# Graph attention on one core: the last two steps aggregate ahead of the logits, and the results leave by halves

### Which function is being tuned?

```python
h = relu(layernorm(x))
h_src, h_dst = (h @ W_src.T).reshape(n, H, D), (h @ W_dst.T).reshape(n, H, D)
e_src, e_dst = (einsum('nhd,hd->nh', t, a) for t, a in ((h_src, attn_src), (h_dst, attn_dst)))
a = edge_softmax(leaky_relu(e_src[src] + e_dst[dst]), dst, n)
h_neigh = segment_sum(a[:, :, None] * h_src[src], dst)
h_edge = (X_edge @ W_edge.T).reshape(-1, H, D)
e_edge = einsum('ehd,hd->eh', h_edge, attn_edge)
a2 = edge_softmax(leaky_relu(e_edge + e_dst[dst]), dst, n)
out = x + (h_dst + h_neigh + segment_sum(a2[:, :, None] * h_edge, dst)).reshape(n, H * D)
```

### What was edited?

In the last two steps (`near_end`) TensorE sums the preceding chunk before it turns the logits: all 16 tiles in step 47, 12 of 16 in step 48, where the last four follow the logits. ScalarE copies the windows out at the start of these steps, and VectorE divides and finishes the chunk two back at their start instead of between the links. The windows of chunks 47 and 48 are divided, finished and stored one by one (`part`), with buffers in a part of `xe` that is free by then; those of chunk 47 inside the softmax of step 48. In the last chunk the two tiles of padding are left out of transposes, projections, copies, messages and sums (`real`).

```diff
+        end_buffer = xe[:, (chunks - 3) % BUFS, :, :]
+        part_rows, part_own, part_other = (end_buffer[:, 4 * k:4 * k + 4, :] for k in range(3))
+        part_divisors = below
         turn_ps = [ps(f"turn_ps{i}") for i in range(2)]
...
             return TILES if not (isinstance(c, int) and c == chunks - 1) else -(-edges // P) - (chunks - 1) * TILES
+        def real(c, some):
+            return [t for t in some if t < gathers(c)]
+        def packs_of(c):
+            return [real(c, p) for p in packs if real(c, p)]
+        def near_end(c):
+            return isinstance(c, int) and c >= chunks - 2
+        def last_one(c):
+            return isinstance(c, int) and c == chunks - 1
...
             over(sp, chunks, BUFS, step)
-            store_windows(chunks - 2)
-            store_windows(chunks - 1)
+            for k in range(4):
+                u = 2 * (chunks - 2) + k
+                sp.wait_ge(S["part_ready"], k + 1)
+                first = sp.value_load(hm_i[0:1, 0, u:u + 1], min_val=0, max_val=nodes)
+                sp.wait_ge(S["windows_out"], u * 16)
+                sp.dma_start(out[bass.ds(first, P), :], part_rows[:, k, :]).then_inc(S["windows_out"], 16)
             sp.wait_ge(S["windows_out"], 16 * halves)
...
                 pe.wait_ge(S["hot_ready"], 2 * c + m // (quads // 2) + 1)
-                for j in range(4):
+                for j in range(len(real(c, range(4 * m, 4 * m + 4)))):
                     last = pe.transpose(turn_ps[m % 2][:, j * P:(j + 1) * P], hot[:, q, 4 * m + j, :], ident[:, :])
...
                     pe.wait_ge(S["parts_ready"], c + 1)
-                for j, t in enumerate(packs[n]):
+                for j, t in enumerate(real(c, packs[n])):
                     o = j * HROW
...
-                for n in range(len(packs)):
+                for n in range(len(packs_of(c))):
                     project(c, i, q, n)
...
                     wait(pe, S["agg_out"], u - 1)
-                for t in range(s * HALF + t0, s * HALF + t1):
+                for t in real(d, range(s * HALF + t0, s * HALF + t1)):
                     pe.matmul(agg_ps[s][:, 0:G * GC], hot[:, q, t, :], msg[:, t, :, :].rearrange("p g k -> p (g k)"),
...
                 after = ahead(c, i, q, 1)
+                if near_end(c):
+                    sums_of(0, 0, HALF)
+                    sums_of(1, 0, HALF // 2)
+                    if not last_one(c):
+                        sums_of(1, HALF // 2, HALF)
+                    turn_logits(c)
+                    if last_one(c):
+                        sums_of(1, HALF // 2, HALF)
+                    gather_ends(c)
+                    if after:
+                        turn(*after, 0)
+                    spread_starts(c)
+                    if after:
+                        turn(*after, 1)
+                    turn_weights(c)
+                    if after:
+                        front_rest(*after)
+                    return
                 sums_of(0, 0, 4)
...
                 wait(act, S["proj_ready"], c * len(packs))
-                act.activation(turned[:, 4 * m:4 * m + 4, :], turn_ps[m % 2][:, :].rearrange("p (a f) -> p a f", a=4),
+                n = len(real(c, range(4 * m, 4 * m + 4)))
+                act.activation(turned[:, 4 * m:4 * m + n, :], turn_ps[m % 2][:, 0:n * P].rearrange("p (a f) -> p a f", a=n),
                                ACT.Copy).then_inc(S["turned_out"], 1)
...
                 act.wait_ge(S["proj_ready"], c * len(packs) + n + 1)
-                act.activation(he[:, q, packs[n][0]:packs[n][-1] + 1, :],
-                               proj_ps[n % 2][:, 0:len(packs[n]) * HROW].rearrange("p (a f) -> p a f", f=HROW), ACT.Copy
+                some = real(c, packs[n])
+                act.activation(he[:, q, some[0]:some[-1] + 1, :],
+                               proj_ps[n % 2][:, 0:len(some) * HROW].rearrange("p (a f) -> p a f", f=HROW), ACT.Copy
                                ).then_inc(S["he_ready"], 1)
             def front_rest(c, i, q):
-                for n in range(len(packs)):
+                for n in range(len(packs_of(c))):
                     he_copy(c, i, q, n)
...
                 act.wait_ge(S["agg_done"], u + 1)
-                wait(act, S["result_ready"], d)
+                if last_one(d):
+                    act.wait_ge(S["part_ready"], s + 1)
+                else:
+                    wait(act, S["result_ready"], d)
                 act.activation(agg_sb[:, s, :], agg_ps[s][:, 0:G * GC], ACT.Copy).then_inc(S["agg_out"], 1)
...
                 after = ahead(c, i, q, 1)
+                if near_end(c):
+                    for s in range(2):
+                        window_out(c - 1, s)
                 if after:
...
                 for s in range(2):
-                    if not (isinstance(c, int) and c == 0):
+                    if not (isinstance(c, int) and c == 0) and not near_end(c):
                         window_out(c - 1, s)
...
+            def part(d, s):
+                k = 2 * (d - chunks + 2) + s
+                q = d % BUFS
+                def link(ins, step):
+                    ins.then_inc(S["part_link"], 1)
+                    v.wait_ge(S["part_link"], 4 * k + step)
+                v.wait_ge(S["agg_out"], 2 * d + s + 1)
+                window_sums = agg_sb[:, s, :].rearrange("p (g k) -> p g k", k=GC)
+                share = part_divisors[:, s, :]
+                link(v.tensor_scalar(share, window_sums[:, :, DH], 0.5, None, ALU.max), 1)
+                link(v.reciprocal(share, share), 2)
+                for g0, out_rows in ((0, part_own[:, k, :]), (HEADS, part_other[:, k, :])):
+                    last = v.tensor_tensor(out_rows.rearrange("p (g k) -> p g k", k=DH), window_sums[:, g0:g0 + HEADS, 0:DH],
+                                           bc(share[:, g0:g0 + HEADS], 2, DH), ALU.mult)
+                link(last, 3)
+                v.wait_ge(base_in[q], 32 * (d // BUFS + 1))
+                link(v.tensor_tensor(part_own[:, k, :], base_rows[:, q, s, :], part_own[:, k, :], ALU.add), 4)
+                v.tensor_tensor(part_rows[:, k, :], part_other[:, k, :], part_own[:, k, :], ALU.add
+                                ).then_inc(S["part_ready"], 1)
             links = 9
...
                 done = [0]
-                windows_before = not (isinstance(d, int) and d < 2)
+                windows_before = not (isinstance(d, int) and d < 2) and not near_end(d)
+                if near_end(d):
+                    v.wait_ge(S["msg_ready"], 2 * d)
+                    divide(d - 2)
+                    finish(d - 2, i + (q - 2) // BUFS, (q - 2) % BUFS)
...
                 v.wait_ge(gather_sem[q], 16 * (TILES * i + gathers(d)))
-                v.wait_ge(S["he_ready"], (d + 1) * len(packs))
+                v.wait_ge(S["he_ready"], d * len(packs) + len(packs_of(d)))
                 link(v.tensor_reduce(edst_edge, he[:, q, :, ROW:HROW].rearrange("p t (a h) -> p t h a", a=PARTS),
...
                     divide(d - 2)
+                if last_one(d):
+                    part(d - 1, 0)
                 v.wait_ge(S["across_in"], d + 1)
...
                     finish(d - 2, i + (q - 2) // BUFS, (q - 2) % BUFS)
+                if last_one(d):
+                    part(d - 1, 1)
                 v.wait_ge(S["start_ready"], d + 1)
...
                     wait(v, S["agg_done"], 2 * d - 1 + s)
-                    a, b = s * HALF, (s + 1) * HALF
+                    a, b = s * HALF, min((s + 1) * HALF, gathers(d))
                     w = wt_ps[:, a * G:b * G].rearrange("p (t g o) -> p t g o", g=G, o=1)
...
                                     rows[:, q, a:b, 0:P].rearrange("p t (h k) -> p t h k", k=DH),
-                                    w[:, :, 0:HEADS, :].to_broadcast([P, HALF, HEADS, DH]), ALU.mult)
+                                    w[:, :, 0:HEADS, :].to_broadcast([P, b - a, HEADS, DH]), ALU.mult)
                     v.tensor_tensor(msg[:, a:b, HEADS:G, 0:DH],
                                     he[:, q, a:b, 0:P].rearrange("p t (h k) -> p t h k", k=DH),
-                                    w[:, :, HEADS:G, :].to_broadcast([P, HALF, HEADS, DH]), ALU.mult
+                                    w[:, :, HEADS:G, :].to_broadcast([P, b - a, HEADS, DH]), ALU.mult
                                     ).then_inc(S["msg_ready"], 1)
...
             over(v, chunks, BUFS, step)
-            v.wait_ge(S["msg_ready"], 2 * chunks)
-            for d in (chunks - 2, chunks - 1):
-                divide(d)
-                finish(d, d // BUFS, d % BUFS)
+            for s in range(2):
+                part(chunks - 1, s)
```

More of the change, by code:

```diff
@@ L210, in gnn_program @@
             weights_ready rescale_ready diag_ready factors_ready wt_ready msg_ready
-            agg_done agg_out carried final_link half_result result_ready windows_out
+            agg_done agg_out carried final_link half_result result_ready windows_out part_link part_ready
```

### Where does the old version spend its time?

How to read it: one execution, slowest core, us unless ns; L and a number is a source line. 1 busy time by engine, 2 the same in 40 slices (tenths; PEclk the granted TensorE clock), 3 DMA queues, 4 the chain that set the end, 5 groups by cost and what they waited for, 6 DMA issues and landing times.

```text
span 1050.7 us, 21406 instructions
## 1 busy us (share of the span) xinstructions
PE 912.0 (87%) x5548; PEld 758.1 (72%) x5548; DVE 782.9 (75%) x2092; ACT 333.5 (32%) x768; POOL 758.1 (72%) x814
## 2 busy tenths in 40 slices
PE   6669898988899889889889889889889988979886
PEld 6668776777687678678678668767767767867774
DVE  8767776777786768778678678678777867867765
ACT  6233332333233234233224224323323423323330
POOL 5477777777777777777777777777777777777760
PEclk9879999999899989989989989999989999999999
DMA  9695454454445345445445445444544544544420
GB/s 248 194 336 169 117 165 121 116 152 131 114 122 162 111 125 161 114 119 166 114 116 161 121 114 148 137 114 120 165 114 120 163 116 118 163 118 116 122 59 16
DMA packets 116171, 143.80 MB, mean 137 GB/s; under 512 B 39856, under 2 KB 97072, under 8 KB 109872
## 3 DMA queue, kind: packets, MB, share of 16 engines
q1 hardware_dynamic: 90688, 88.99, 27.1%
q0 software_dynamic: 25024, 54.50, 21.5%
q10 hardware_dynamic: 432, 0.00, 0.0%
HBM read 126.95 MB, written 16.46 MB: 136 GB/s over the span
## 4 chain that ended last, share of the span: by engine, by line
POOL 68%; issue 23%; PE 3%; ACT 2%; DVE 2%; DMA 1%; POOLq 0%; SPq 0%; ACTq 0%
POOL rows L434 68%; PE agg_ps L576 1%; ACT hot_memory L676 1%; DMA table<-hot_memory 1%; PE proj_ps L530 0%; DMA xn<-x 0%; DMA rows<-table,idx 0%; ACT he L665 0%; ACT spread L651 0%; POOLq L234 0%; PE agg_ps L586 0%; DVE bn L770 0%; PE turn_ps L518 0%; POOL normal L418 0%; DVE msg L979 0%
## 5 line engine op out<-in xcount | busy, mean ns | idle before, releaser
L434 POOL DMA_INDIRECT rows<-table,idx x782 | 741.9, 949 | 249.7 <-issue 238.1
L576 PE MATMUL agg_ps<-msg,hot_memory 128*128 128x264 f32 x1568 | 428.4, 415 | 0.3 <-DVE msg L979 0.3
L576 PEld LDWEIGHTS agg_ps<-msg,hot_memory 128*128 128x128 f32 x1568 | 300.7, 205 | 45.2 <-DVE msg L979 0.8
L530 PE MATMUL proj_ps<-w_edge_t,xe 128*128 128x132 f32 x1568 | 274.6, 312 | 0.0
L530 PEld LDWEIGHTS proj_ps<-w_edge_t,xe 128*128 128x128 f32 x1568 | 243.0, 193 | 13.0 <-ACT turned L690 0.2
L690 ACT ACTIVATE turned<-turn_ps 128x512 bf16<-128x512 f32 x196 | 117.0, 597 | 422.1 <-PE turn_ps L518 421.8
L697 ACT ACTIVATE he<-proj_ps 128x432 f32<-128x432 f32 (+1 forms) x294 | 138.8, 489 | 107.1 <-PE proj_ps L531 106.2
L912 DVE TENSOR_REDUCE scan_ps<-he 128x64 f32<-128x192 f32 x49 | 18.6, 380 | 158.3 <-DMA rows<-table,idx 145.5
L531 PE MATMUL proj_ps<-window,turned 128*128 128x12 bf16 x784 | 134.6, 172 | 0.0
L518 PE MATMUL turn_ps<-ident,hot_memory 128*128 128x128 f32 x784 | 130.7, 292 | 2.2 <-DVE hot_memory L843 2.2
L843 DVE TENSOR_TENSOR hot_memory<-wt_ps,rel 128x1024 f32<-128x1024 f32 x98 | 119.3, 1220 | 0.0
(11 more groups left out here) (109 smaller groups left out, 780.1 us busy)
## 6 DMA issues: line engine op xcount, KB each, us to landing
xe<-edge SPq DMA_DIRECT2D x49, 1024.0 KB
rows<-table,idx POOLq DMA_INDIRECT x782
runs<-dst_runs SPq DMA_DIRECT2D x49, 192.0 KB
base_rows<-base SPq DMA_DIRECT2D x98, 64.0 KB
out<-result SPq DMA_DIRECT2D x98, 64.0 KB
table<-hot_memory SPq DMA_DIRECT2D x12, 272.0 KB, 4.0
xn<-x SPq DMA_DIRECT2D x6, 512.0 KB, 7.0
base<-xn SPq DMA_DIRECT2D x3, 1024.0 KB, 10.2
```

The lines of the kernel that those rows point to most:

```text
L434: g_.indirect_dma_start(out=rows[:, q, t, :], out_offset=None, in_=table[:, :], in_offset=bass.IndirectOffsetOnAxis(ap=idx[:, q, t:t + 1], ...
L530: pe.matmul(proj_ps[n % 2][:, o:o + ROW], xe[:, q, t, :], w_edge_t[:, :], start=True, stop=True)
L576: pe.matmul(agg_ps[s][:, 0:G * GC], hot[:, q, t, :], msg[:, t, :, :].rearrange("p g k -> p (g k)"), start=(t == s * HALF), stop=False)
```

### What were the times without the change?

| | before |
|---|---|
| median of 3 runs | 1051.79 us (1051.49 to 1052.76) |
| profiled execution: its time / its span | 1052.57 us / 1050.7 us |
| TensorE matmul busy | 912.0 us (87%) |
| VectorE busy | 782.9 us (75%) |
| GpSimd busy | 758.1 us (72%) |
| ScalarE busy | 333.5 us (32%) |
| chain that ended last | GpSimd 68%, issue 23%, TensorE 3% |

### Did it help?

Run time stayed within half a per cent, up by 0.44%.

| | before | changed |
|---|---|---|
| median of 5 runs | 1051.84 us (1051.49 to 1054.35) | 1056.92 us (1055.87 to 1058.8) |
| ratio to before, 95% interval | | 1.0044 (1.003 to 1.0058) |
| profiled execution: its time / its span | 1052.57 / 1050.7 us | 1055.87 / 1054.0 us |
| TensorE matmul busy | 912.0 us (87%) | 905.9 us (86%) |
| VectorE busy | 782.9 us (75%) | 785.1 us (74%) |

The account below looks back on a forecast made before the run. GpSimd bounds most of the kernel; after 1001 us TensorE and VectorE take turns. Terms: 3.6 - 0.9 - 0.5 - 2.4 = -0.2 us, plus 1.5 for the clock, +1.3 us: 1053.0 us, range 1049.4 to 1055.6.

Parts of the forecast that it names:

- Logits of step 47 near 1009.5, weights 1 us later than before: Step 47: sixteen tiles with carries take about 9 us, so logits near 1009.5 instead of 1005.8, weights about 1 us later.
- The last projection ends 1.5 us earlier than before: Last chunk's projection: two tiles and half a quad of transposes shorter (about 0.9 us), so it ends about 1.5 us earlier.
- way to slower: Step 47's bare softmax chain: clock falls there too, last projection slow, everything behind 2 us later, 1055.1 us; slower 0.32.
- Weights of step 48 at about 1034.4: Step 48: twelve tiles before the logits and two divisions before the weights move the weights from 1030.75 to about 1034.4.
- The final sums start cold, +1.5 us: Final aggregation: TensorE nearly idle for several microseconds ahead of it, so it starts slow, about +1.5 us.
- Two tiles, half a division, one store: 0.9, 0.5 and 2.4 us: Kernel end, gains: two tiles less 0.9 us, last division half as wide 0.5, one store instead of two about 2.4.
- the rivals: Last two steps: clock also falls in step 47, 1055.1 us (slower 0.32); clock holds, near 1051 us (faster 0.17).

Follow-up runs that it names:

- changed, second trace: The changed kernel run once more with no edit, for a second trace: 1057.28 us, ratio 1.0046, span 1056.6 us.
- changed, clock held: The changed kernel with matmuls of no use put into TensorE's waits of the last two steps: 1052.78 us, ratio 1.0008.

### Why was the prediction wrong?

Main cause: the new order took TensorE's sums out of the gaps of the softmax chain and put them in front of it. With the old order put back (and with it the two divisions of chunk 47 moved out of step 48's softmax to the end), and the shorter last chunk, the halves and the separate stores kept, the kernel took 1047.76 us, 4.1 us less than before and 9.5 us less than the changed kernel, which took 1057.28 us beside it. Those 9.5 us are two costs of about the same size: TensorE's clock, which falls in the emptied chains (with idle matmuls in TensorE's waits the changed kernel took 1052.78 us, 4.5 us less), and the lost overlap (the other 5 us, of which the two divisions are the smaller part). In step 48 there was no wait to fill: before, TensorE went on to that step's logits with no idle time, and the new order in step 48 alone, with the old one in step 47, took 1054.04 us, 6.3 of the 9.5 us.

The traces can be cut at three marks: TensorE's first sum in step 47, its first sum in step 48, and the turning of step 48's weights. Each column but the first is the time from one mark to the next, worked out from timelines and spans:

| kernel | step 47 starts at | to step 48's sums | to its weights | to the end |
|---|---|---|---|---|
| before | 1001.24 | 21.11 | 8.40 | 19.95 |
| changed, first trace | 1001.07 | 21.20 | 13.51 | 18.22 |
| changed, second trace | 1002.80 | 21.79 | 13.51 | 18.50 |
| changed, clock held | 1002.44 | 18.90 | 13.30 | 16.16 |
| changed, old order | 1001.13 | 19.96 | 8.45 | 16.16 |

With the clock held the changed kernel ends as long after the weights as with the old order (16.16 us). Of the 5.1 us between their spans (1050.8 and 1045.7 us) the third stretch makes 4.85 us, 13.30 against 8.45: the lost overlap. The rest is a start 1.31 us later and a second stretch 1.06 us shorter. Moving the two divisions of chunk 47 out of that chain took 1.31 us off it (logits to weights 6.12 for 7.43 us); the other 3.5 us (11.99 us in the third stretch with the divisions moved, against 8.45) go with the sums ahead of the logits. The start of step 47 goes with the clock of the step before: from 984 to 996 us it was granted at 0.86 in the three traces that start at 1001.07 to 1001.24, and at 0.72 in the two that start at 1002.44 and 1002.80. The clock cost 2.3 us in the second column, 0.2 in the third and 2.1 in the last, between the first trace and the one with the clock held: 4.6 us.

Point by point:

- "Logits of step 47 near 1009.5, weights 1 us later than before": right (1009.16; 1014.83 for 1013.87). The 9 us that it gave the sums with their carries would have made 1010.2; they took 8.1 us.
- "The last projection ends 1.5 us earlier than before": wrong, and this is the step that failed: the sum put the clock's fall in step 47 at nothing. Step 48's sums began at 1022.27, before at 1022.35 (row below). The projection ran cold: the granted clock was 0.50 from 1013.5 to 1019 us, after a chain in which TensorE had little work. From the start of step 47 to step 48's sums it took 0.1 us more than before instead of 1.5 us less; with the clock held it took 2.3 us less than that. The prediction had this as its way to slower, at 2 us and 1055.1 us; the size was right, and it belonged into the sum. Both traces of the changed kernel show it. Alone it does not reach the measured 1056.92 us.

```profile
1022.35 2.03 PE L576 MATMUL agg_ps<-msg,hot_memory 128*128 128x264 f32 x8
```

- "Weights of step 48 at about 1034.4": they came at 1035.78, because the stretch before them was late; the lost overlap itself was sized right. From the sums to the weights it took 13.51 us; the prediction's own marks (1022.3 less 1.5, to 1034.4) make 13.6.
- "The final sums start cold, +1.5 us": right in kind, too small. The first eight tiles took 5.90 us, and 3.83 with the clock held: 2.1 us.
- "Two tiles, half a division, one store: 0.9, 0.5 and 2.4 us": right. The second half of the sums took 2.83 for 3.73 us; from the end of the last copy of sums to the last result it was 1.62 for 2.22 us; from there to the end 3.66 for 6.12 us.
- Not in the prediction: the wait that the change fills was slack. Before, TensorE idled 2.52 us in step 47 because VectorE waited for the gathered rows of chunk 47 (row below), so TensorE could come late without harm: in a kernel with the old order in step 47 it came 2.04 us later than in the trace of before, and the logits were still on time. With all sums ahead of the logits a delay goes through: in the second trace TensorE came 1.73 us later, its logits too, and the span was 2.6 us longer. The predicted range rested on one start, at 1001.24.

```profile
1004.64 0.38 DVE L912 TENSOR_REDUCE scan_ps<-he 128x64 f32<-128x192 f32 x1 [3.95 <-DMA rows<-table,idx]
```

The first pair of traces makes +3.3 us, the prediction +1.3: the failed step is 1.6 us of the difference, the final sums 0.6, and an earlier start takes 0.2 back. The medians make +5.1 us. The first trace of the changed kernel is of its shortest run, and that of before is of a run 0.7 us above the median; later starts as in the second trace could make up the rest, but this is not shown: runs of before spread as far, from 1051.18 to 1054.27 us.

### What carries over to other kernels?

Work that fills the gaps of a chain on another engine can be worth more there than ahead of it, even if a wait stands ahead of it: here 9.5 us were lost for a wait of 2.5 us filled, about 3.5 us of it by moving the sums, 1.3 by two divisions put into the chain and 4.5 by the clock. Where a change empties TensorE for several microseconds, put the clock's fall into the sum, once for each stretch of heavy matmuls that follows (2.3 and 2.1 us here), not into the rivals. And read a wait as slack too: ask what its absence would let through.

### What did the runs show of the hardware?

- Matmuls of no use kept TensorE's clock up: with 37 of them in its waits (26 in step 48, 11 in step 47) the granted clock was 1.00 from 1009 to 1048 us, where it had been 0.50 from 1013.5 to 1019 and from 1033.6 to 1042 us, and the kernel was 4.5 us faster for more work. The Trainium skill, "TensorE: Matmul & The Clock Gate" (What's actually happening), has it that the throttled state is the default and activity releases it; this run agrees.
- The clock fell in step 47 of the changed kernel behind short waits: it was granted at 0.85 from 1012.0 to 1012.5 us and at 0.50 behind that, and the longest wait of TensorE's matmuls in the step until then was 1.46 us, with short matmuls around it.
- Where the wait fell away, the clock stayed up: with the old order in step 47 the clock was 0.58 from 1005.8 to 1009.9 us in the trace of before, behind the wait of 2.52 us, and 1.00 in a run in which TensorE came so late that there was no wait.
- How long the clock stays low differs between executions of the same program: from 988 to 992 us, in step 46, it was 0.94 in one trace of the changed kernel and 0.57 in the other, with TensorE busy all the time in both.
